# The first four weight units stored piece by piece, in the order k, v, q, q, with v not split

### What is the reference?

```python
def attention(query, context):             # 64 x 512 each, per batch element
    q = query @ Wq                         # 512 x 4096: 32 heads of 128
    k, v = context @ Wk, context @ Wv      # 512 x 1024: 8 heads of 128
    q, k = rope(q), rope(k)
    scores = where(mask == 0, -1e9, q @ k.T / sqrt(128))
    return (softmax(scores) @ v) @ Wo      # Wo: 4096 x 512

x = x + attention(layernorm(x), ctx)
P = layernorm(x) @ U1                      # rank 128
gate, up = split(P @ V1 + b1)              # 1376 each
x = x + ((silu(gate) * up) @ U2) @ V2 + b2
```

### Which lines change?

The weights of the first four units are stored a second time, in a tensor `first`, in which each chunk of 128 x 512 is one contiguous 256 KB; before, a chunk was 128 rows of 2 KB with 8 KB from one to the next. The order of the four becomes k, v, q, q. x is loaded behind two chunks of k, not ahead of them. The first v unit is multiplied whole, not half split. TensorE's opening matmuls are 12, not 9, and the transpose of x moves from the middle of k to the middle of v.

```diff
-UNITS = [("k", 0), ("q", 0), ("v", 0), ("q", 1), ("k", 1), ("q", 2), ("v", 1), ("q", 3)]
+UNITS = [("k", 0), ("v", 0), ("q", 0), ("q", 1), ("k", 1), ("q", 2), ("v", 1), ("q", 3)]
...
-SPLIT.update({("k", 0): 0, ("q", 0): 2, ("v", 0): 2, ("q", 1): 2, ("q", 2): 2, ("q", 4): 3, ("q", 6): 3})
+SPLIT.update({("k", 0): 0, ("v", 0): 0, ("q", 0): 2, ("q", 1): 2, ("q", 2): 2, ("q", 4): 3, ("q", 6): 3})
...
-START_HIGH, START_LOW = [3, 1, 1], [2, 3]
+START_HIGH, START_LOW = [2, 1, 1], [1, 3]
...
-WARM_START = 9
+WARM_START = 12
...
-X_AT, MASK_AT = (0, 0), (3, 0)
+X_AT, MASK_AT = (0, 2), (3, 0)
 BY_CHUNKS = 4
+GRAIN = 1
...
             for n in range(BY_CHUNKS):
-                u, g = UNITS[n]
-                for c in range(CHUNKS):
+                for c in range(0, CHUNKS, GRAIN):
                     if (n, c) == MASK_AT:
                         sp.dma_start(mask_raw, t["mask"]).then_inc(mask_in, 16)
                     if (n, c) == X_AT:
                         sp.dma_start(x[:], t["x"]).then_inc(x_in, 16)
-                    sp.dma_start(raw[:, n, c], t["w" + u][g, :, c]).then_inc(chunk_in[n][c], 16)
+                    sp.dma_start(raw[:, n, c:c + GRAIN], t["first"][n, c // GRAIN]).then_inc(chunk_in[n][c // GRAIN], 16)
...
-            project(("k", 0), range(X_AFTER))
+            project(("k", 0))
+            project(("v", 0), range(X_AFTER))
             pe.wait_ge(ident_ok, 1)
             pe.wait_ge(xn_ok, 1)
             transpose_rows(xn, 0).then_inc(tq_full, 1)
-            project(("k", 0), range(X_AFTER, CHUNKS))
+            project(("v", 0), range(X_AFTER, CHUNKS))
             project(("q", 0))
-            project(("v", 0))
             project(("q", 1), range(2))
...
+    first = [shared["w" + u][g].reshape(P, CHUNKS // GRAIN, GRAIN, E).transpose(1, 0, 2, 3)
+             for u, g in UNITS[:BY_CHUNKS]]
+    shared["first"] = np.ascontiguousarray(np.stack(first))
```

More of the change, by code:

```diff
@@ L152, in xattn_ffn @@
         raw_in = [sem(f"raw_in{i}") for i in range(RAW)]
-        chunk_in = [[sem(f"chunk_in{n}_{c}") for c in range(CHUNKS)] for n in range(BY_CHUNKS)]
+        chunk_in = [[sem(f"chunk_in{n}_{c}") for c in range(CHUNKS // GRAIN)] for n in range(BY_CHUNKS)]
         x_in, c_in, pos_in, mask_in, rope_in = (sem(n) for n in ("x_in", "c_in", "pos_in", "mask_in", "rope_in"))
@@ L182, in arrived @@
             if AT[u] < BY_CHUNKS:
-                return chunk_in[AT[u]][c], 16
+                return chunk_in[AT[u]][c // GRAIN], 16
             return raw_in[slot(u)], 16 * (AT[u] // RAW + (slot(u) >= BY_CHUNKS))
```

### What did one profiled run look like?

The page is one execution under the profiler, slowest core; times in us unless marked ns, Lnnn a source line. Parts: engine busy times, 40 slices in busy tenths (PEclk is TensorE's granted clock), DMA queues, the critical chain, the costliest instruction groups (busy, mean ns, idle before and its releaser), DMA issues.

```text
span 120.7 us, 1601 instructions; the slowest of 8 cores (115.5 to 120.7 us)
## 1 busy us (share of the span) xinstructions
PE 103.5 (86%) x515; PEld 75.7 (63%) x515; DVE 84.3 (70%) x146; ACT 66.7 (55%) x160; POOL 25.4 (21%) x28
## 2 busy tenths in 40 slices
PE   6707999839997999899699997999899999679980
PEld 6603444414673876675577774777687788469960
DVE  0280069212499999999999999999899825942522
ACT  4241180030895763949759399395999370553520
POOL 3040000830009360504207025052200200400000
PEclk9995589986999999999999999999999999985999
DMA  2789998999999999988201973953999700000002
GB/s 38 160 147 328 354 236 92 297 428 334 318 320 334 326 328 334 339 356 301 114 5 24 339 331 62 402 231 49 347 325 367 233 0 0 0 5 0 0 0 87
DMA packets 6615, 25.02 MB, mean 207 GB/s; under 512 B 1104, under 2 KB 1584, under 8 KB 4432
## 3 DMA queue, kind: packets, MB, share of 16 engines
q1 hardware_dynamic: 6416, 24.80, 63.9%
q0 software_dynamic: 48, 0.13, 0.4%
q10 hardware_dynamic: 144, 0.00, 0.1%
HBM read 24.67 MB, written 0.26 MB: 207 GB/s over the span
## 4 chain that ended last, share of the span: by engine, by line
DVE 35%; PE 28%; DMA 12%; SPq 9%; issue 7%; ACT 7%; DVEq 0%; ACTq 0%
DVE wl L427 15%; DMA raw<-wq_d 12%; PE YB L617 9%; DVE t L427 9%; SPq L220 8%; PE QB L617 7%; ACT probs L357 5%; PE OB L785 2%; DVE sm L511 2%; DVE rmax L513 2%; DVE ol L427 2%; PE QB L792 2%; PE OB L682 1%; DVE vl L427 1%; DVE y L427 1%
## 5 line engine op out<-in xcount | busy, mean ns | idle before, releaser
L427 DVE TENSOR_TENSOR wl<-raw,wh 128x1024 fp32r<-128x1024 f32 (+1 forms) x34 | 43.3, 1298 | 9.7 <-ACT wh L288 9.7
L288 ACT ACTIVATE wh<-raw 128x1024 fp32r<-128x1024 f32 (+1 forms) x34 | 31.0, 937 | 9.0 <-DMA raw<-wq_d 8.2
L254 POOL TENSOR_TENSOR rot<-t 128x512 f32<-128x512 f32 x10 | 16.1, 1614 | 17.1 <-DVE t L427 17.1
L357 ACT ACTIVATE probs<-sm,rmax 128x64 f32<-128x64 f32 x32 | 10.8, 338 | 12.5 <-DVE rmax L513 12.5
L617 PE MATMUL QB<-wh,xh 128*128 128x512 f32 x24 | 11.1, 463 | 1.9 <-DVE wl L427 1.9
L617 PE MATMUL YB<-raw,cf 128*128 128x512 f32 x12 | 8.4, 826 | 4.6 <-DMA raw<-wk_d 4.6
L264 POOL TENSOR_TENSOR probs<-probs,rinv 128x256 f32<-128x256 f32 x8 | 4.9, 613 | 33.7 <-DVE rinv L518 33.7
L617 PE MATMUL QB<-raw,xf 128*128 128x512 f32 x16 | 9.4, 708 | 2.3 <-DMA raw<-wq_d 2.3
L617 PE MATMUL YB<-wh,oh 128*128 128x512 f32 x23 | 11.1, 481 | 0.0
L427 DVE TENSOR_TENSOR t<-QB,rope 128x256 f32<-128x256 f32 (+1 forms) x24 | 10.7, 500 | 0.0
L658 PEld LDWEIGHTS SB<-kT,qT 128*128 128x128 f32 x64 | 8.1, 191 | 3.0 <-ACT qT L288 2.4
(11 more groups left out here) (130 smaller groups left out, 191.1 us busy)
## 6 DMA issues: line engine op xcount, KB each, us to landing
raw<-wo_d SPq DMA_DIRECT2D x8, 1024.0 KB, 8.0
raw<-wq_d SPq DMA_DIRECT2D x6, 1024.0 KB, 15.9
raw<-wq_d SPq DMA_DIRECT2D x8, 256.0 KB, 11.7
v<-v_d SPq DMA_DIRECT2D x1, 1376.0 KB, 11.2
raw<-wk_d SPq DMA_DIRECT2D x4, 256.0 KB, 8.3
raw<-wv_d SPq DMA_DIRECT2D x4, 256.0 KB, 8.6
raw<-wk_d SPq DMA_DIRECT2D x1, 1024.0 KB, 15.8
raw<-wv_d SPq DMA_DIRECT2D x1, 1024.0 KB, 19.6
```

What stands on the lines that cost most here:

```text
L254: nc.gpsimd.tensor_tensor(rot[:, r % 2], t1[:, r % 2], t2[:, r % 2], ALU.add).then_inc(rot_ok, 1)
L288: return nc.scalar.activation(dst, src, ACT.Copy)
L357: ins = nc.scalar.activation(probs[:, g % 2, c], sm[:, c], ACT.Exp, bias=rmax[:, g % 2, n:n + 1], accum_out=rsum[:, g % 2, n:n + 1])
L427: return nc.vector.tensor_tensor(o, a, b, op)
```

### How fast was the old version?

| quantity | value |
|---|---|
| time, median of 3 runs | 122.87 us (121.9 to 124.39) |
| span of the profiled execution, slowest core | 120.7 us |
| spans of all 8 cores | 115.5 to 120.7 us |
| PE busy | 103.5 us (86%) |
| DVE busy | 84.3 us (70%) |
| ACT busy | 66.7 us (55%) |
| POOL busy | 25.4 us (21%) |
| DMA | 25.02 MB, mean 207 GB/s |

### Faster or slower?

The edit saved 4.4% of the run time.

The kernel after takes 117.02 us (median of 4 runs, 116.11 to 117.58); the kernel before, on the same chip, took 123.39 us (median of 4 runs). The ratio is 0.9555, with a 95% interval of 0.9432 to 0.9677: faster by 4.5%. Executions more than 1.5% above the fastest of their kernel, or with the cores of one die longer at a lower clock, are left out of every ratio here but not out of the medians; of the kernel before, 123.9 and 124.39 us are such, so the ratio sets a mean of 122.4 us against 116.9 us, a gain of 5.5 us, where the medians differ by 6.4. The profiled execution took 117.11 us; its slowest core has a span of 115.3 us (all cores 112.3 to 115.3).

What follows compares the result with a forecast made beforehand. It took the wait for the fourth unit, q1, to bound the kernel to about 30 us, then VectorE, then TensorE. Rate gain 1.8 us, all other terms 0: 122.87 - 1.8 = 121.1 us, range 118.5 to 123.5.

Steps and rivals of the forecast that it cites:

- What bounds the kernel there: To about 30 us the wait for the fourth unit, q1; then VectorE full until about 85 us, then TensorE.
- The gain from the rate: Core 7, 16 to 20 us: 154 GB/s against core 2's 362 loses 2.3 us; contiguous chunks expected to gain about 1.8.
- The discount for contention that no layout cures: Third and fourth units' loads: some of the 2.3 us may be eight cores meeting in memory; expected gain about 1.8.
- v unsplit worth 0: VectorE saves a 1.23 us subtraction where it idled 4.66 us; TensorE's extra 0.5 us hides ahead of q1's wait: 0.
- x later, k whole first, worth 0: Before the fourth unit: the transpose of x is delayed into time that waits for weights, so 0.
- The warm-up worth 0 or a little: Longer opening matmuls end before the first weights: 0, or a little back from a clock that falls less.
- The way to the other side: Slow stretch: core contention; q0 crowds q1, first scores about 1.5 us later: 124.4 us; over 2% slower 0.08.

### Why the prediction missed

The prediction was 121.1 us, a gain of 1.8 us, with a range from 118.5 us; the kernel takes 117.02 us, which is 5.5 us less by the ratio and 6.4 us less by the medians. The prediction named the right mechanism and sized it at a third.

The main cause of the measured outcome is the layout of the first four units in memory. In the kernel before, the 2 KB rows of a chunk lie 8 KB apart. With only the reads changed to contiguous chunks, the kernel before went to a ratio of 0.9525, as far as the full change (0.9555); with everything but the layout changed it stayed at 0.993. And it is the pitch of the rows, not the gaps between them: with the rows still separate but 10 KB apart the ratio was 0.9427, with the same copy and 8 KB 0.9801.

- **What bounds the kernel there** (the arrival of the fourth unit, q1, then VectorE): right for the slowest core, core 7, and not for most. Core 7 took q1 up at 26.13 us before and at 21.20 us after, 4.9 us earlier. Behind it the clock counted too, which the prediction had looked at for the warm-up alone: before, the four matmuls that took q1 up needed 3.59 us, with a granted clock of 0.72 in 26 to 32 us, after 2.00 us at 1.00, 1.6 us less. Of these 6.5 us the next unit, k1, which core 7 now waits for, takes 1.1 back, by difference: the first masking of the scores came 5.4 us earlier and the span is 5.4 us shorter. In the kernel before only cores 3 and 7 had that lower clock, and they are the cores whose chain ahead of the masking rests on q1. On cores 1, 4, 5 and 6 it rested on k1 already: core 5 took k1 up at 29.19 us before and 24.59 us after, and its masking moved from 32.03 to 27.43 us, by the same 4.6 us. So the median core gained less than the slowest (masking 31.9 to 27.6 us). Why the clock fell on two cores and not on others that had waited as long is open. From the first masking to the end core 7 takes 86.8 us both times.
- **The gain from the rate, the step that failed** (2.3 us, "the whole of it", cut to 1.8): the prediction took the bytes ahead of q1 as given, "only the rate can move it", and sized the rate on one stretch, 16 to 20 us, of one core. Both were too little. First, the rate was low outside that stretch too. From 2 to 26 us the windows' mean rates add up to 6.3 MB moved per core before and 7.1 MB after; the 0.8 MB between them are 2.4 us at the 337 GB/s of the later stretch. Second, a chunk is there only when the last of its rows is. Adding up the same windows from 2 us to the moment at which q1 is used gives 5.3 MB after and 6.1 MB before, though what is issued up to q1 is 4.85 MB in both (four units, the context, x and the mask): in the old layout another 0.8 MB, which belongs to later loads, had overtaken the fourth unit's slowest rows. That is 2.4 us more, and 2.4 + 2.4 makes up, within rounding, the 4.9 us between the two uses (25.4 and 20.6 us, medians). On core 7 alone the two parts are 3.4 and 1.5 us. All four kernels that read at a pitch of 8 KB had moved 6.0 to 6.1 MB when q1 was used, the four others 5.2 to 5.3. That the surplus is overtaking is worked out from the sums of bytes, not seen on single packets. On six cores of after TensorE did not wait for q1 at all, so its landing moved by at least as much as its use.
- **The discount for contention that no layout cures** (half a microsecond): an error too. The mean in 16 to 20 us rose from 199 to 337 GB/s, the level of the stretches around it, so nothing was left over to discount. The one core that had had 362 GB/s before was the sign of it. (The queues were read as equally full on both cores; their shares were 0.95 and, on the faster one, 1.08.)
- **v unsplit worth 0**: borne out. (The 1.4 us of the two chunks when split stands in no line that the prediction showed; it is what the same six matmuls of q1 take on the chain of before, 1.40 us, against 1.88 us for four whole ones.) VectorE still idled 3.54 us before the subtractions of k1. All parts but the layout, this one among them, gave 0.7% together in the old layout, and on top of the new one nothing that could be measured (0.9555 with them, 0.9525 without, with intervals that overlap).
- **x later, k whole first, worth 0**: borne out in the same two comparisons; they were not tried one by one.
- **The warm-up worth 0 or a little**: 9 opening matmuls in place of 12 gave 0.9449, no slower. The reason given, that it ends before the first weights, does not hold: on five of the eight cores of after TensorE went from the opening matmuls to the weights without waiting for a DMA. In the kernel before, core 7 had a granted clock of 0.61 and 0.53 in 8 to 12 and 12 to 16 us, and then waited 2.32 us for q1, into which that loss fell. The kernel with rows 10 KB apart had 0.50 to 0.65 on three cores in 8 to 12 us and reached the full gain.
- **The way to the other side** (contention, and q0 crowding with q1): did not come about. The kernel after has its masking 0.8 us later (27.6 us) than the one with the new layout alone (26.8 us), but with 9 opening matmuls and the same new order it came at 26.7 us, so nothing of this is shown to be crowding.

The gain ends where the next wait begins. After, the chain of core 7 rests on k1, taken up at 25.67 us, with the cores' mean rate at 329 to 337 GB/s from 16 to 32 us. The Trainium skill, HBM Reference, Specifications, gives about 358 GB/s as a core's share while both cores of a memory domain stream. The means here lie a little under it, while the kernel before had a mean of 368 GB/s from 12 to 16 us, a little over it. From 16 us on, then, a better rate has little left to give. Ahead of that, with 215 GB/s in 2 to 8 us and 291 in 8 to 12 us, there may be more; no run here tried it, nor fewer bytes ahead of k1.

### What carries over to other kernels?

When a tile is cut into pieces so that they land sooner, look at what the cut does to the source: the pieces of a row-major block lie at the block's pitch. Store them contiguously, or pad the pitch; padding by a quarter did as well as contiguity here. And size a rate that is too low over all stretches up to the landing that ends the wait, on all cores, not on the worst stretch alone; then add what the slowest piece of the last load waits for. Look at the chain of a middling core too: what the slowest one waits for can be its own.

### What did the runs show of the hardware?

Reads of 128 rows of 2 KB at a pitch of 8 KB were slow on all eight cores at once: 142 GB/s from 2 to 8 us, against 223 GB/s at a pitch of 10 KB with the same rows, packets and order, and a ratio of 0.9801 against 0.9427 for the kernel. The Trainium skill, DMA: Bandwidth & Descriptors, Latency and other measured facts, reports a fall of the copy rate at row pitches that are large powers of two, from 207 GB/s at 512 KiB to 103 at 4 MiB, restored there by a pad of 4 KiB, and takes the mechanism (streams in lock step that meet in the same channels) for an inference. The runs here agree in kind, at a pitch of 8 KB and with a pad of 2 KB; the mechanism is not shown by them either, and only these two pitches were tried.

The place of the data counts as well, though less: the same strided reads from a tensor of its own, in place of pieces of three tensors, gave a ratio of 0.9801. The mean rate rose in 8 to 12 us (335 in place of 276 GB/s) and in 16 to 20 us (291 in place of 199), but not in 2 to 8 us (142 and 156) nor in 12 to 16 us (293 and 368). Why is open.

The low rate does not show as idle DMA engines: core 7's share in 16 to 20 us was 0.95 before with 154 GB/s and 1.03 after with 326. Busy share and rate have to be read together.
